# Probabilities scaled on GpSimd, and the feed-forward input staged and scaled at other places in ScalarE's order

**Profiler page.** One profiled execution on the slowest core, in us unless ns is written; L12 is line 12 of the kernel. 1 busy time (PEld: TensorE's weight loads), 2 busy tenths in 40 slices (PEclk: granted clock), 3 DMA queues, 4 the chain that ended last, 5 costly groups with the idle time before them and its releaser, 6 DMA issues. The chain is left out here.

```text
span 4173.3 us, 94867 instructions
## 1 busy us (share of the span) xinstructions
PE 3630.9 (87%) x32450; PEld 2832.9 (68%) x32642; DVE 3384.3 (81%) x6545; ACT 2980.1 (71%) x5852; POOL 2315.4 (55%) x2780
## 2 busy tenths in 40 slices
PE   5776698998998998989988989998989899999896
PEld 3454577776777776767776767777777777777774
DVE  7997788887887878878878878878878888788785
ACT  4654577777777777777777777777777777777774
POOL 2332565665655655555656656655556565566562
PEclk8998799999999999999999999999999999999998
DMA  1000200000000000100000100000100000000000
GB/s 50 0 0 0 59 2 0 0 0 5 25 2 0 0 0 5 25 2 0 0 0 5 25 2 0 0 1 5 25 2 0 0 1 5 3 1 0 0 1 21
DMA packets 29158, 28.16 MB, mean 7 GB/s; under 512 B 8596, under 2 KB 26306, under 8 KB 27618
## 3 DMA queue, kind: packets, MB, share of 16 engines
q1 hardware_dynamic: 28898, 24.85, 2.4%
HBM read 22.75 MB, written 2.10 MB: 6 GB/s over the span
## 5 line engine op out<-in xcount | busy, mean ns | idle before, releaser
L1155 POOL TENSOR_TENSOR b_qk<-b_qk,b_other 128x512 f32<-128x512 f32 x768 | 966.8, 1280 | 711.5 <-DVE b_other L899 711.5
L1162 POOL TENSOR_TENSOR b_qk<-b_qk,b_inv 128x512 f32<-128x512 f32 x768 | 847.4, 1135 | 683.3 <-DVE b_inv L946 683.3
L1256 PE MATMUL b_mix<-b_y,b_wvo 128*128 128x128 f32 x6144 | 753.4, 276 | 0.7 <-ACT b_y L1041 0.7
L1256 PEld LDWEIGHTS b_mix<-b_y,b_wvo 128*128 128x128 f32 x6144 | 719.8, 193 | 1.7 <-ACT b_y L1041 1.5
L897 DVE TENSOR_TENSOR b_qk<-b_proj,b_table 128x512 f32<-128x512 f32 x768 | 520.9, 678 | 120.5 <-ACT b_sq L1021 107.4
L1041 ACT ACTIVATE b_y<-b_mix 128x512 f32<-128x512 f32 x768 | 421.3, 612 | 224.5 <-PE b_mix L1226 224.5
L1021 ACT ACTIVATE b_sq<-b_proj 128x512 f32<-128x512 f32 x768 | 432.9, 598 | 124.3 <-PE b_proj L1197 116.3
L899 DVE TENSOR_TENSOR b_other<-b_proj,b_table 128x512 f32<-128x512 f32 x768 | 518.8, 676 | 0.0
L1215 PE MATMUL b_turned<-ident,b_qk 128*128 128x128 f32 x3072 | 412.2, 277 | 89.0 <-ACT b_keys L1107 75.5
L902 DVE TENSOR_REDUCE b_ss<-b_sq 128x8 f32<-128x512 f32 x768 | 485.1, 670 | 0.0
L1215 PEld LDWEIGHTS b_turned<-ident,b_qk 128*128 128x128 f32 x3072 | 352.6, 143 | 181.0 <-POOL b_qk L1162 129.2
(11 more groups left out here) (209 smaller groups left out, 6519.1 us busy)
## 6 DMA issues: line engine op xcount, KB each, us to landing
b_wqk<-in_Wqkv_dram SPq DMA_DIRECT2D x6, 1024.0 KB, 5.1
b_wvT<-in_WvT_dram SPq DMA_DIRECT2D x6, 512.0 KB, 7.7
b_wo<-in_Wo_dram SPq DMA_DIRECT2D x6, 512.0 KB, 9.6
a_xin<-in_xT_dram SPq DMA_DIRECT2D x1, 2048.0 KB, 7.6
a_xtok<-in_x_dram SPq DMA_DIRECT2D x8, 256.0 KB, 6.7
out_dram<-c_tok SPq DMA_DIRECT2D x8, 256.0 KB, 2.3
b_wqk<-in_W_dram SPq DMA_DIRECT2D x6, 341.0 KB, 2.9
b_qk_scale<-in_qk_scale_dram SPq DMA_DIRECT2D x6, 128.0 KB, 5.2
```

Of the source, the lines that this page charges most:

```text
L1155: pool.tensor_tensor(qk[:, i, j, :], qk[:, i, j, :], other[:, j, :], ALU.add).then_inc(rope_summed.sem, 1)
L1162: pool.tensor_tensor(x, x, inv[:, i, 8 * j:8 * j + 8].unsqueeze(2).to_broadcast([P, 8, DH]), ALU.mult).then_inc(normed.sem, 1)
L1256: mm = pe.matmul(mix[:, 0, 0:P], wvo[:, 2 * c + h, :], y[:, c, h, :], start=(h == 0 and c == 0), stop=(h == 1 and c == PAIRS - 1))
```

**Timings so far.**

| what | value |
| --- | --- |
| median of 3 runs | 4170.39 us (4170.24 to 4175.85) |
| the profiled execution's own time | 4175.19 us |
| its span | 4173.3 us |
| busy PE, DVE, ACT, POOL | 87%, 81%, 71%, 55% |
| step 3 of one sequence (2005.6 to 2030.3 us) | 24.70 us; PE 20.41, DVE 17.98, ACT 18.48, POOL 11.65 busy |
| step 0 of the next (2030.3 to 2048.2 us) | 17.90 us; PE 17.08, DVE 15.10, ACT 13.31, POOL 10.50 busy |
| step 1 (2048.2 to 2064.2 us) | 16.00 us; PE 14.90, DVE 14.33, ACT 11.89, POOL 11.55 busy |
| step 2 (2064.2 to 2080.1 us) | 15.90 us; PE 15.26, DVE 14.23, ACT 13.17, POOL 11.45 busy |

**Computes.**

```
def attn_layer(x, Wqkv, qs, ksc, Wo):         # 16 heads of 64, windows of 32 tokens
    q, k, v = split(x @ Wqkv)
    q, k = rotary(l2norm(q) * qs), rotary(l2norm(k) * ksc)
    sim = einsum('bhwie,bhwje->bhwij', q, k_of_two_windows) * 8.0   # masked
    attn = softmax(sim, -1)
    return einsum('bhwij,bhwje->bhwie', attn, v_of_two_windows) @ Wo

def ffn_layer(x, g, bln, W1, b1, W2, b2):
    xn = (x - mu) / sqrt(var + 1e-05) * g + bln
    a, gate = split(xn @ W1 + b1)
    return a * gelu(gate) @ W2 + b2

for i in range(6):
    x = attn_layer(shift_tokens(x), ...) + x
    x = ffn_layer(shift_tokens(x), ...) + x
```

**Patch.** The multiplication of the probabilities by the reciprocal of their sum moves from VectorE, where it followed the sums, to GpSimd, where it stands behind the scaling of the next tile's queries and keys. The shifted copy of the feed-forward input (`xf`) moves on ScalarE from the middle of step 2 to its end. Its transposes move on TensorE from step 2 to step 3, into the second half of the PSUM tensor `mix`, and the copy out of it (`xn`) from the end of step 2 to step 3. In step 3, the first scaling of the normalised input (`xn_hi`) stands ahead of the exps, the gelu table is loaded ahead of the last two mix copies, and the first two squares of the next tile stand behind the second gelu instead of ahead of the first.

```
 VectorE
                     if l1:
                         for j in range(2):
                             wait(dve, exped, n - 1, j)
+                            if j == 0:
+                                wait(dve, weighed, n - 2)
                             dve.tensor_reduce(half_heads(total, j), half_heads(prob, j), AX.X, ALU.add).then_inc(totalled.sem, 1)
                         wait(dve, totalled, n - 1)
                         dve.reciprocal(total[:, :], total[:, :]).then_inc(inverted.sem, 1)
                         wait(dve, inverted, n - 1)
-                        for j in range(2):
-                            dve.tensor_tensor(half_heads(prob, j), half_heads(prob, j), wide(total, j), ALU.mult).then_inc(weighed.sem, 1)
 ScalarE
                     if cur:
                         square(2, t)
                         square(3, t)
+                    if prev and t == 3:
+                        wait(act, f_turned, it - 1)
+                        act.activation(xn[:, :, :].rearrange("p t d -> p (t d)"), mix[:, 1, :], ACT.Identity).then_inc(f_copied.sem, 1)
...
-                    if prev and t == 2:
-                        wait(act, attn_added, it * TILES - 1)
-                        wait(act, f_out, it - 2)
-                        for h in range(2):
-                            ch = slice(DH * h, DH * h + DH)
-                            cp = act.activation(xf[ch, :], at_slot(ch, before)[:, PAD - h:PAD - h + L], ACT.Identity)
-                        cp.then_inc(f_staged.sem, 1)
...
+                    def scale_norm(x):
+
+                        wait(act, f_back, it - 1)
+                        act.activation(x, flat(turned[1]), ACT.Identity, scale=vec[:, LN_G:LN_G + 1],
+                                       bias=vec[:, LN_B:LN_B + 1]).then_inc(f_scaled.sem, 1)
+
+                    if prev and t == 3:
+                        scale_norm(xn_hi[:, :])
                     if l1:
                         for j in range(2):
                             wait(act, subtracted, n - 1, j)
                             act.activation(prob[:, 8 * j:8 * j + 8, :], prob[:, 8 * j:8 * j + 8, :], ACT.Exp).then_inc(exped.sem, 1)
-                    if cur and (t < TILES - 1 or following is not None):
+                    if cur and (t < TILES - 1 or following is not None) and not (prev and t == 3):
                         square(0, t + 1)
                         square(1, t + 1)
                     if cur:
                         wait(act, keys_turned, n)
                         act.activation(keys[:, t, :, :].rearrange("p w d -> p (w d)"), flat(turned[0]), ACT.Identity).then_inc(keys_placed.sem, 1)
-                    if prev and t == 2:
-                        wait(act, f_turned, it - 1)
-                        act.activation(xn[:, :, :].rearrange("p t d -> p (t d)"), flat(turned[1]), ACT.Identity).then_inc(f_copied.sem, 1)
                     if prev and t == 3:
-                        wait(act, f_back, it - 1)
-                        for x in (xn_hi[:, :], xnT):
-                            act.activation(x, flat(turned[1]), ACT.Identity, scale=vec[:, LN_G:LN_G + 1],
-                                           bias=vec[:, LN_B:LN_B + 1]).then_inc(f_scaled.sem, 1)
+                        scale_norm(xnT)
+                        act.preload_act_table_set("gelu_and_others")
                     if l2:
                         place(2)
                         place(3)
+                    if prev and t == 2:
+                        wait(act, attn_added, it * TILES - 1)
+                        wait(act, f_out, it - 2)
+                        for h in range(2):
+                            ch = slice(DH * h, DH * h + DH)
+                            cp = act.activation(xf[ch, :], at_slot(ch, before)[:, PAD - h:PAD - h + L], ACT.Identity)
+                        cp.then_inc(f_staged.sem, 1)
                     if prev and t == 3:
-                        for c in range(len(CHUNKS)):
-                            open_gate(c)
+                        open_gate(0)
+                        open_gate(1)
+                        if cur and following is not None:
+                            square(0, t + 1)
+                            square(1, t + 1)
+                        open_gate(2)
                         act.preload_act_table_set("natural_log_exp_and_others")
 GpSimd (its old loop body is now prepare)
+                def weigh(n):
+
+                    wait(pool, inverted, n - 1)
+                    for j in range(2):
+                        x = prob[:, 8 * j:8 * j + 8, :]
+                        pool.tensor_tensor(x, x, total[:, 8 * j:8 * j + 8].unsqueeze(2).to_broadcast([P, 8, 2 * WIN]),
+                                           ALU.mult).then_inc(weighed.sem, 1)
+
+                for t in range(TILES):
+                    cur, l1, _ = lags(t, prev, new)
...
+                    if cur:
+                        prepare(t, n, i)
+                    if l1:
+                        weigh(n)
 TensorE
+                    if prev and t == 3:
+                        wait(pe, f_staged, it - 1)
+                        wait(pe, placed, n - 3 if l3 else it * TILES - 1)
+                        for k in range(TILES):
+                            mm = pe.transpose(mix[:, 1, P * k:P * k + P], xf[:, P * k:P * k + P], ident[:, :])
+                        mm.then_inc(f_turned.sem, 1)
                     if cur:
                         project(2, t)
                         project(3, t)
...
-                    if prev and t == 2:
-                        wait(pe, f_staged, it - 1)
-                        wait(pe, p_placed, n - 2 if l2 else it * TILES - 1)
-                        for k in range(TILES):
-                            mm = pe.transpose(turned[1][:, k, :], xf[:, P * k:P * k + P], ident[:, :])
-                        mm.then_inc(f_turned.sem, 1)
```

More of the change, by code:

```diff
@@ L826, in _ @@
         def _(dve):
-            credit = (rotated, squares_summed, norm_step, top_found, subtracted, totalled, inverted, weighed,
+            credit = (rotated, squares_summed, norm_step, top_found, subtracted, totalled, inverted,
                       attn_added, f_norm_step, hidden, f_added, tables_made, vec_made, b2_made, fixed_made,
@@ L1131, in _ @@
         def _(pool):
-            for ev in (low_staged, tokens_doubled, rope_summed, normed):
+            for ev in (low_staged, tokens_doubled, rope_summed, normed, weighed):
                 pool.sem_inc(ev.sem, 2 * ev.per)
@@ L1140, in stage_low, with prepare @@
                     pool.tensor_tensor(x_lo[:, i, :], xs[:, i, WIN:], x_hi[:, i, :].bitcast(F32), ALU.subtract).then_inc(low_staged.sem, 1)
[L1142 to L1146, removed]
+                prev = before is not None
+                def prepare(t, n, i):
                     wait(pool, keys_turned, n - 2)
@@ L1163, in body @@
                                            ALU.mult).then_inc(normed.sem, 1)
+                def weigh(n):
[6 more added lines that the diff above has]
+                    cur, l1, _ = lags(t, prev, new)
+                    n = it * TILES + t
+                    i = t % 2
+                    if cur and t == 0 and not ahead:
+                        stage_low(0)
+                    if cur:
+                        prepare(t, n, i)
+                    if l1:
+                        weigh(n)
             rounds(pool, body)
@@ L1211, in turn_qk @@
                             wait(pe, wvo_placed, layer, 2 + p)
-                        if p == 1 and prev and t == 3:
-                            wait(pe, f_copied, it - 1)
                         for c in range(4):
@@ L1320, in body @@
                         wait(pe, attn_added, n - 3)
+                        if prev and t == 3:
+                            wait(pe, f_copied, it - 1)
                         if older is not None and t == 0:
@@ L1359, in body @@
                                 wait(pe, keys_placed, n)
-                            elif prev:
-                                wait(pe, f_copied, it - 1)
                             else:
```

**Estimate beforehand.** TensorE bounds steps 1 and 2, ScalarE's path step 3. Gains of 0.46 us and 0.4 less 0.15 us make about 0.7 us a sequence, 34 us over 48, plus a few at layer starts: 4134 us, range 4085 to 4172.

**After the run.** The kernel now needs 2.4% less time.

The changed kernel took 4072.61 us (median of 4 runs, 4070.64 to 4078.25) against 4172.35 us of the kernel before beside it: ratio 0.9764, 95% interval 0.9751 to 0.9777.

A forecast was written before the change was run, and what follows sets the result against it.

The forecast's parts named there:

- what is left is TensorE's wait of 0.23 us for the second rotation, in two steps of a sequence: 0.46 us.: In steps 1 and 2, removing VectorE's multiplications saves only TensorE's 0.23 us wait for the second rotation, 0.46 us a sequence.
- Step 3: ScalarE's path: squares about 0.65 us later, 1.07 us gone ahead of first gelu; net gain 0.4 us, less 0.15 for transposes.
- The slower case: Later squares push VectorE's norm and all of step 3 back 0.65 us, nothing given back: 4180 us; chance of slower 0.11.
- GpSimd: Takes the multiplications at about 1135 ns each, 436 us in all, into 683 us idle ahead of its scalings.

**Why the prediction was right about the direction and too small by two thirds.**

**Main cause of the outcome: TensorE no longer waits for VectorE's first two rotations of a step.** VectorE's two multiplications stood right ahead of these rotations. With them moved to GpSimd and nothing else changed, the kernel took 4104.15 us instead of 4173.84, 70 of the 98 us. That VectorE's order counts, and not how much it has to do, was shown by the changed kernel with VectorE doing the multiplications itself behind the second rotation: 4081.32 us, and 72.75 us for a sequence that no layer start and no half clock touches, the same as with GpSimd. GpSimd's scalings of queries and keys became faster in both kernels (1045 ns against 1135 ns). No run parts that from the order, but in the timeline the gain lies where TensorE waits for VectorE alone: from a step's first transposes to its second ones it took 4.91 us before and takes 4.09 us now, and from there to the next step's first ones 11.07 us before and 11.08 us now.

**The step that failed: "what is left is TensorE's wait of 0.23 us for the second rotation, in two steps of a sequence: 0.46 us."** The place and the two steps were right and the size was wrong: the waits for the first two rotations cost 0.82 us a step, 1.63 us a sequence in the changed kernel, where 0.46 us was forecast. Of the 0.82 us, 0.30 stood ahead of the matmul behind the first rotation, which the prediction did not price, and 0.52 behind it. The 0.23 us was read from the idle time before a matmul row. A matmul row goes on to its modelled end after the next one could have started: the matmuls of 512 columns start 0.23 us apart, and each row is 0.40 us long. So a gap in the starts is partly covered by the row before it, and the first rows behind a wait are longer (0.50 us). The weight loads do not hide it: ahead of them the same two waits were 0.24 and 0.66 us, 0.90 in all, and the page had 125.6 us of PEld idle for VectorE's rotations against 38.0 us in the matmul row. That sum is too large in its turn: it also holds 0.83 us a sequence of step 3, where the multiplications moved alone took these waits away and the step stayed 24.9 us long. The Trainium skill says in "Trainium Kernel Development and Optimization", section Performance Expectations, that matmul busy time is a bad metric of how close a kernel is to its roofline, because matmuls are pipelined, and that the busy share of the weight loads is a good one. For idle time this trace shows the like: 0.23 us by the matmul rows and 0.90 us by the weight loads, where the step lost 0.82 us.

**The term that was missing: TensorE's clock.** In step 3 of the kernel before, TensorE waited 2.11 us for the scaled feed-forward input, and in 27 of 48 sequences products behind it ran at a granted clock of 0.50, the 1.2 GHz level. Matmuls of 512 columns then started 0.42 us apart instead of 0.23, and a sequence took up to 1.1 us longer. With that wait filled by eight matmuls whose result is not used and nothing else changed, the kernel before took 4150.82 us, 23 us less. The change empties the wait in another way, by scaling `xn_hi` ahead of the exps, and only 4 sequences have such products left. The prediction put the clock at nothing: it took the rows of one sequence, which happened to be one at full clock. "TensorE: Matmul & The Clock Gate", section "Wait — 56ns, not 53.3ns?", of the Trainium skill gives 426.7 ns from start to start for 512 columns at the cold clock; the trace agrees, with 0.42 us.

**Step 3: right in direction, smaller in size.** The prediction had staging delay the squares and VectorE by about 0.65 us, the squares moved behind the gelus give back 1.07 us, and a net gain of 0.25 us after the transposes. VectorE's subtraction came 0.82 us later after the first transposes (13.73 us against 12.91), and the last group of products with W1 started 0.14 us earlier (23.23 against 23.37), about half of the forecast gain. With the feed-forward moves alone it started at 23.38 us, so by themselves they gave this step nothing. The slower case, in which nothing is given back, did not come.

**The prediction added up its parts, and they do not add.** The moves of the feed-forward input without the moved multiplications made the kernel 12.6 us slower, 4186.43 us; on top of the moved multiplications they are worth 31.5 us (4104.15 to 4072.61). In the 24 sequences that no layer start touches, the traces of these two kernels differ by 27.5 us: 0.49 us for each from the steps themselves, 11.7 us in all, and 15.8 us of half clock. Of the 0.49 us, about 0.33 come from step 2. It took 15.98 us before, 15.50 us with the multiplications moved alone, and takes 15.17 us in the changed kernel. The likely reason, read from ScalarE's order and not tested alone, is the staging copy of 1.27 us in the middle of that step: hidden while VectorE was late, it held the step up once VectorE was early.

**GpSimd: right.** It took the multiplications in 415 us (436 forecast), and in the trace no engine waits for them.

What stays open is in which sequences the clock falls behind waits of under 1 us, as it did with the feed-forward moves alone in 9 of the 24 sequences, 1.6 us each, and why that kernel's stretches at the end of a layer grew by 24.9 us. The 24 sequences hold 50.7 of the 97.1 us by which the traces of the kernel before and the changed one differ; the rest lies around the layer starts and was not taken apart.

**What to carry to other kernels.**

Price a wait of TensorE by the starts of its matmuls, or by the idle time ahead of its weight loads, not by the idle time ahead of a matmul row, which here showed 0.23 of 0.82 us; and count it only in the steps whose length it sets. Ask of a queue that is not full which of its entries another engine waits for, and put those first: the same work behind the first two rotations on VectorE was worth nearly as much as on another engine. Look at several rounds of a loop before its wait is priced, since the same wait of 2.11 us brought no half clock in some rounds and up to 1.1 us of it in others, and two changes that each look small alone may free each other.

**What was not expected of the hardware.**

Eight more matmuls a sequence made the kernel faster by 23 us (4150.82 against 4173.84): with the wait filled, the products behind it ran at a granted clock of 1.00, and none of the 24 sequences was longer than the others.

A VectorE operation with two SBUF operands was slower beside GpSimd. Its subtraction that makes `xn_lo` took 0.69 us on average before, 1.52 us in the changed kernel, where GpSimd scales the probabilities at that time, and 0.69 us again with these on VectorE. The group in the kernel before, then in the changed one:

```profile
L976 DVE TENSOR_TENSOR b_xn_lo<-b_hid,b_xn_hi 128x512 fp32r<-128x512 f32 x48 | 33.2, 691 | 18.8 <-ACT b_hid L1114 18.8
...
L976 DVE TENSOR_TENSOR b_xn_lo<-b_hid,b_xn_hi 128x512 fp32r<-128x512 f32 x48 | 72.7, 1515 | 10.8 <-ACT b_hid L1097 4.7
```

In turn GpSimd's scaling of queries and keys went from 1135 ns to 1045 ns each, once VectorE's multiplications no longer ran beside it; before, the 288 of 768 that overlapped one took 1287 ns on average and the others 1043 ns. The Trainium skill, "SBUF — State Buffer", section "SBUF: two separate sides", says that VectorE with two SBUF inputs and a GpSimd operation that reads SBUF lock one shared pair of ports for a whole instruction, and the loser waits. The trace agrees: 0.82 us more is most of one GpSimd multiplication of 1101 ns, while rotations that read one operand from PSUM took 680 ns where they overlapped GpSimd's multiplications and 683 ns elsewhere.
